# Attention operands as two fp16 parts instead of three bf16 parts, and the second pair's norm first in L1

### What does this kernel compute?

```python
x = x + L0(_gn(x))    # 3x3 conv, weights mixed for each image from 4 experts
x = x + L1(_gn(x))    # 3x3 conv in 4 channel groups, 2-bit weights, 8-bit quantised partial sums
x = x + L2(_gn(x))    # 2-D DCT
x = x + L3(_gn(x))    # attention:
    xs = groupnorm(x) * gn_w + gn_b                      # tokens
    q, k, v = split(xs @ w_proj.T + b_proj)
    attn = softmax(einsum('bihk,bjhk->bijh', q, k) * DK**0.5, axis=j)
    h = einsum('bjhk,bijh->bihk', v, attn) @ w_out.T + b_out
    return h * sigmoid(h) + xs
```

### What does the change do?

q and k are scaled by a power of two each, taken from a bound on their size (the absolute weights times the largest value that a normed input can reach, the greatest over the rows, by small operations on ScalarE, TensorE and VectorE beside L0 and in L1), and split in two fp16 parts. The stack has all four products on 64 rows, plus two rows for the maxima, which are scaled by 2**-15 against rows of 2**15. The exponential takes the scales back. A split has one subtraction instead of two and one rounding copy instead of two for each of q and k; stores go from six to four a pair, loads from seven to four an image with the rows of ones. In L1 the root and the high part of the second pair come ahead of the quantisations, its low part ahead of the clips, and 10 idle matmuls stand before L1.

```diff
-ROWS_L, ROWS_ALL = DK * 7, DK * 7 + 2
+ROWS_L, ROWS_ALL = DK * 4, DK * 4 + 2
...
-        q_parts = part([128, 3, T], BF16)
-        k_parts = part([128, 3, T], BF16)
+        q_parts = part([128, 2, T], F16)
+        k_parts = part([128, 2, T], F16)
...
-        WARM = {"before the taps": 12, "before L0": 8, "before L2 of the second pair": 10, "before q and k": 8}
+        WARM = {"before the taps": 12, "before L0": 8, "before L1": 10, "before L2 of the second pair": 10, "before q and k": 8}
...
+        def stack(eng, p, im):
+            q, k = (to[2 * p + im][0:ROWS_L].rearrange("p h t -> p (h t)") for to in (qs, ks))
+            for part in range(2):
+                eng.dma_start(k[part:ROWS_L:2], k_dram[p, im, :, part].unsqueeze(1).to_broadcast([DK, 2, NH * T])
+                              ).then_inc(s_stack[2 * p + im], 16)
+            eng.dma_start(q, q_dram[p, im].rearrange("d n t -> (d n) t").unsqueeze(1).to_broadcast([2 * DK, 2, NH * T])
+                          ).then_inc(s_stack[2 * p + im], 16)
...
             roots("10")
             high(0)
+            roots("11")
+            high(1)
...
                 for u in range(2 * NG):
-                    if (p, u) == (0, 2):
-                        roots("11")
-                    if (p, u) == (0, 4):
-                        high(1)
...
                             nc.scalar.activation(probs[f % 2][:, 2 * pair:2 * pair + 2, 0:Q_COLS[c]],
-                                                 two(2 * place, Q_COLS[c]), ACT.Exp
+                                                 two(2 * place, Q_COLS[c]), ACT.Exp, scale=exp_scale[:, 0:1]
                                                  ).then_inc(s_taken, 1)
...
-            for p in range(NP):
-                l0(p)
-
+            l0(0)
+            bound_spread()
+            l0(1)
+
+            keep_clock(WARM["before L1"])
             pe.wait_ge(s_w1_quantised, 1)
...
+            def scales():
+                dve.wait_ge(s_bound_spread, 1)
+                link(v.tensor_scalar(qk_scale[:, :], ps[:, 7, 0:2], LEAST, None, ALU.max))
+                link(v.reciprocal(qk_scale[:, :], qk_scale[:, :]))
+                whole_scale = qk_scale[:, :].bitcast(I32)
+                link(v.tensor_scalar(whole_scale, whole_scale, EXPONENT, None, ALU.bitwise_and))
+                link(v.tensor_scalar(qk_scale[:, :], qk_scale[:, :], QK_RANGE, None, ALU.mult))
...
                 for u in range(2 * NG):
-                    if (p, u) == (0, 2):
+                    if (p, u) == (0, 0):
                         low(1)
+                    if (p, u) == (0, 5):
+                        scales()
...
-            def rests():
+            def split():
                 for of in range(2):
                     full(of)
-                for of, (wide, to) in enumerate(((q32, q_parts), (k32, k_parts))):
-                    dve.wait_ge(s_taken, of + 1)
-                    v.tensor_tensor(rest[of][:, :], wide[:, :], to[:, 0, :], ALU.subtract).then_inc(s_rest_low, 1)
-
-
-            def lows():
-                for of, to in enumerate((q_parts, k_parts)):
-                    dve.wait_ge(s_mid, of + 1)
-                    v.tensor_tensor(to[:, 2, :], rest[of][:, :], to[:, 1, :], ALU.subtract).then_inc(s_rest_low, 1)
+                for of, (wide, parts) in enumerate(((q32, q_parts), (k32, k_parts))):
+                    dve.wait_ge(s_biased, of + 1)
+                    dve.wait_ge(s_high_part, of + 1)
+                    v.tensor_tensor(parts[:, 1, :], wide[:, :], parts[:, 0, :], ALU.subtract).then_inc(s_low_part, 1)
```

More of the change, by code:

```diff
@@ L59 @@
 QN, QP, QW = -128.0, 127.0, 3.0
-F32, BF16, F16, I16 = mybir.dt.float32, mybir.dt.bfloat16, mybir.dt.float16, mybir.dt.int16
+NORMED = 40.0
+assert NORMED**2 > 2 * T
+QK_RANGE = 2.0**13
+MAX_UNIT = 2.0**15
+assert DK * QK_RANGE**2 <= MAX_UNIT**2
+LEAST = 1e-6
+EXPONENT = 0x7F800000
+F32, F16, I16, I32 = mybir.dt.float32, mybir.dt.float16, mybir.dt.int16, mybir.dt.int32
 ALU = mybir.AluOpType
@@ L123, in build @@
         table_loaded = sb("table_loaded", [128, 1])
-        ones_rows = sb("ones_rows", [16, 2 * NH * T // 16], BF16)
-        q_bias = sb("q_bias", [128, 1])
+        ones_rows = sb("ones_rows", [16, 2 * NH * T // 16], F16)
+        size_w = sb("size_w", [128, 2 * 128])
+        size_b = sb("size_b", [128, 2])
+        size_gn = sb("size_gn", [128, 2])
+        reach = sb("reach", [128, 1])
+        bound = sb("bound", [128, 2])
+        bound_top = sb("bound_top", [2, 1])
+        bound_diag = sb("bound_diag", [2, 2])
+        ones2 = sb("ones2", [2, 128])
+        qk_scale = sb("qk_scale", [128, 2])
+        qk_bias = sb("qk_bias", [128, 2])
+        exp_scale = sb("exp_scale", [128, 1])
         half_b_out = sb("half_b_out", [128, 1])
@@ L200, in build @@
         row_t = [part([TT, NT, 128]) for _ in range(2)]
-        qs = [part([128, NH, T], BF16) for _ in range(4)]
-        ks = [part([128, NH, T], BF16) for _ in range(4)]
+        qs = [part([128, NH, T], F16) for _ in range(4)]
+        ks = [part([128, NH, T], F16) for _ in range(4)]
         vs = [part([KT, NKT, NH, 2 * DK]) for _ in range(4)]
@@ L210, in build @@
         k32 = part([128, T])
-        rest = [part([128, T]) for _ in range(2)]
-        q_parts = part([128, 3, T], BF16)
-        k_parts = part([128, 3, T], BF16)
+        q_parts = part([128, 2, T], F16)
+        k_parts = part([128, 2, T], F16)
         mx = [part([128, 2, NM]) for _ in range(2)]
@@ L216, in build @@
         mx_all = part([128, UNITS0 + 1])
-        mx_high = part([128, UNITS0 + 2], BF16)
+        mx_high = part([128, UNITS0 + 2], F16)
         mx_split = part([128, 2 * UNITS0 + 2])
-        negm = part([2 * UNITS0 + 2, 128], BF16)
+        negm = part([2 * UNITS0 + 2, 128], F16)
         probs = [part([KT, NH, Q_COLS[1]]) for _ in range(2)]
@@ L287, in build @@
         s_biased = sem("s_biased")
-        s_mid = sem("s_mid")
-        s_rest_low = sem("s_rest_low")
+        s_high_part = sem("s_high_part")
+        s_low_part = sem("s_low_part")
+        s_sizes = sem("s_sizes")
+        s_bound_sum = sem("s_bound_sum")
+        s_bound = sem("s_bound")
+        s_bound_turned = sem("s_bound_turned")
+        s_bound_top = sem("s_bound_top")
+        s_bound_diag = sem("s_bound_diag")
+        s_bound_spread = sem("s_bound_spread")
+        s_scales = sem("s_scales")
         s_stack = [sem(f"s_stack{n}") for n in range(B)]
         s_minus_max = [sem(f"s_minus_max{c}") for c in range(2)]
-        s_stored = [[sem(f"s_stored_{of}{part}") for part in range(3)] for of in "qk"]
+        s_stored = [sem(f"s_stored_{of}") for of in "qk"]
         s_score = sem("s_score")
@@ L340, in place_of @@
             return 2 if n == 1 else 0
-        def full_count(n):
-            return 2 * (n // 3) + n % 3 + 1
         LATE_PRODUCTS = {5: 3, 10: 4, 15: 5}
@@ L352, in at_ring, with n_taken @@
             return len(FIRST) + sum(len(list(ring(t))) for t in range(s)) + list(ring(s)).index(what)
+        def n_taken(n):
+            return n - len(FIRST) + NP + 1
         BANK_ACC, BANK_MAX, MAX_BANKS = 4, 5, 3
@@ L410, in build @@
         EARLY_CHUNKS, EARLY_BANK, EARLY_BANKS = 2 * LEAD + 1, 2, 6
-        STACK_DMAS = 7
+        STACK_DMAS = 4
         def n_pool(s):
@@ L432, in nth_stats, with store_part @@
             return list(STATS).index(name) + 1
[L436 to L466, removed]
+        def stack(eng, p, im):
[5 more added lines that the diff above has]
+                          ).then_inc(s_stack[2 * p + im], 16)
+        def store_part(eng, p, part, of):
+            eng.wait_ge((s_high_part, s_low_part)[part], 2 * p + of + 1)
+            to = (q_dram, k_dram)[of][p, :, :, part].rearrange("i d (h t) -> (i d) h t", h=NH)
+            eng.dma_start(to, (q_parts, k_parts)[of][:, part, :]).then_inc(s_stored[of], 16)
         @block.sync
@@ L514, in _ @@
             for p in range(NP):
-                store_parts(sp, p)
-                for of, part in np.ndindex(2, 2):
-                    sp.wait_ge(s_stored[of][part], 16 * (p + 1))
+                for part, of in np.ndindex(2, 2):
+                    store_part(sp, p, part, of)
+                for of in (1, 0):
+                    sp.wait_ge(s_stored[of], 32 * (p + 1))
                 if p == 0:
[L519 to L525, removed]
+                    for im in range(2):
+                        stack(sp, p, im)
                     minus_max(0)
@@ L552, in l3_dma @@
                 if s < 2:
-                    for late in (False, True):
-                        stack(sp, 1, s, late)
+                    stack(sp, 1, s)
                 if s >= 1:
@@ L592, in _ @@
             last.then_inc(s_zeros, 1)
-            nc.gpsimd.memset(ones_rows[:, :], 1.0).then_inc(s_ones_rows, 1)
+            nc.gpsimd.memset(ones_rows[:, :], MAX_UNIT).then_inc(s_ones_rows, 1)
             for a in split1:
@@ L615, in _ @@
                 pool.wait_ge(s_pool_sums, p + 1)
```

(128 more changed lines are left out.)

### What did one profiled run look like?

How to read it: one execution, slowest core, us unless ns; L and a number is a source line. 1 busy time by engine, 2 the same in 40 slices (tenths; PEclk the granted TensorE clock), 3 DMA queues, 4 the chain that set the end, 5 groups by cost and what they waited for, 6 DMA issues and landing times.

```text
span 264.7 us, 4123 instructions; the slowest of 8 cores (262.1 to 264.7 us)
## 1 busy us (share of the span) xinstructions
PE 213.5 (81%) x1502; PEld 99.4 (38%) x1502; DVE 187.3 (71%) x482; ACT 138.6 (52%) x199; POOL 28.4 (11%) x35
## 2 busy tenths in 40 slices
PE   0299994989895864685599999999999999989751
PEld 0196431444575663234233333332333333322110
DVE  4579975345568658599788789898899876823236
ACT  1259210674531352133555667666775665978562
POOL 7000000000030200228000000000020020700200
PEclk9999997799998867597979999999999999999995
DMA  6910007676000049910503700066700620007301
GB/s 163 283 45 4 0 2 114 95 116 92 4 7 2 30 152 195 203 28 3 183 1 67 148 1 2 2 141 86 24 2 4 22 13 1 2 5 23 71 1 61
DMA packets 7916, 15.89 MB, mean 60 GB/s; under 512 B 2552, under 2 KB 6072, under 8 KB 7768
## 3 DMA queue, kind: packets, MB, share of 16 engines
q1 hardware_dynamic: 7896, 15.62, 32.8%
HBM read 8.87 MB, written 3.21 MB: 46 GB/s over the span
## 4 chain that ended last, share of the span: by engine, by line
PE 48%; DVE 23%; issue 10%; DMA 8%; ACT 4%; SPq 3%; POOL 2%; POOLq 1%; DVEq 0%; ACTq 0%
PE ps L1034 23%; PE ps L1134 10%; PE ps L962 4%; DVE arena L1538 3%; DMA par<-par_in 3%; DVE arena L1534 3%; DMA arena<-k_dram 3%; PE ps L977 2%; DMA arena<-arena 2%; PE ps L1129 2%; DVE arena L1395 2%; SPq L454 1%; PE ps L903 1%; DVE bn L1271 1%; PE ps L1028 1%
## 5 line engine op out<-in xcount | busy, mean ns | idle before, releaser
L1538 DVE TENSOR_REDUCE arena<-ps 128x1 f32<-128x392 f32 x164 | 84.3, 560 | 14.2 <-PE ps L1034 13.4
L853 ACT ACTIVATE arena<-ps 128x768 f32<-128x768 f32 (+1 forms) x96 | 75.3, 823 | 36.3 <-PE ps L1034 35.8
L1034 PE MATMUL ps<-arena 112*128 112x392 bf16 (+2 forms) x384 | 82.8, 344 | 11.1 <-DMA arena<-k_dram 6.2
L1034 PEld LDWEIGHTS ps<-arena 112*128 112x128 bf16 (+1 forms) x384 | 32.4, 100 | 72.9 <-DVE arena L1538 28.6
L1134 PE MATMUL ps<-arena 128*32 128x400 f32 (+1 forms) x384 | 41.4, 503 | 0.3 <-ACT arena L853 0.3
L962 PE MATMUL ps<-arena 96*128 96x392 f16 x96 | 20.5, 371 | 5.2 <-DMA arena<-arena 4.5
L735 ACT ACTIVATE arena<-ps,arena 128x784 int16<-128x784 f32 x16 | 14.5, 914 | 14.4 <-PE ps L962 13.7
L1534 DVE TENSOR_REDUCE arena<-ps 128x2 f32<-128x784 f32 x18 | 16.4, 967 | 4.3 <-PE ps L1034 4.3
L666 ACT ACTIVATE root<-tot 128x1 f32<-128x1 f32 (+1 forms) x8 | 1.6, 202 | 30.6 <-DVE tot L1287 30.6
L639 POOL TENSOR_TENSOR arena<-arena 128x784 f32<-128x784 f32 x3 | 5.5, 1843 | 104.6 <-DMA arena<-arena 104.6
L935 PE MATMUL ps<-arena 128*64 128x392 f32 x96 | 16.3, 494 | 0.2 <-issue 0.2
(11 more groups left out here) (155 smaller groups left out, 214.7 us busy)
## 6 DMA issues: line engine op xcount, KB each, us to landing
arena<-arena SPq DMA_DIRECT2D x32, 84.2 KB, 2.6
arena<-k_dram SPq DMA_DIRECT2D x8, 196.0 KB
arena<-q_dram SPq DMA_DIRECT2D x8, 196.0 KB
q_dram<-arena SPq DMA_DIRECT2D x6, 196.0 KB, 2.1
k_dram<-arena SPq DMA_DIRECT2D x6, 196.0 KB, 2.2
arena<-k_dram SPq DMA_DIRECT2D x4, 294.0 KB
arena<-q_dram SPq DMA_DIRECT2D x4, 294.0 KB
arena<-w_in SPq DMA_DIRECT2D x1, 1152.0 KB, 13.0
```

The source lines that it names most:

```text
L853: nc.scalar.activation(probs[f % 2][:, 2 * pair:2 * pair + 2, 0:Q_COLS[c]], two(2 * place, Q_COLS[c]), ACT.Exp).then_inc(s_taken, 1)
L1034: return nc.tensor.matmul(to[0:rows, :], stationary, moving, start=start, stop=stop)
L1538: v.tensor_reduce(mx[img % 2][:, c, unit:unit + 1], ps[:, max_bank(n + c), 0:CH], AX.X, ALU.max).then_inc(s_max_taken, 1)
```

### What were the times without the change?

| | us |
|---|---|
| three runs | 265.95, 274.32, 272.58 (median 272.58) |
| profiled execution, own time | 266.51 |
| its span, slowest core (all cores 262.1 to 264.7) | 264.7 |
| TensorE busy | 213.5 (81%) |
| VectorE busy | 187.3 (71%) |
| ScalarE busy | 138.6 (52%) |
| GpSimd busy | 28.4 (11%) |
| mean granted clock of the slowest core | 0.930 |

### Faster or slower?

The kernel now needs 34.5% more time.

The changed kernel takes 358.32 us (median, 355.96 to 360.2) against 272.97 us before; the ratio is 1.345, with a 95% interval of 1.338 to 1.352. It is slower by a third. The median of before is above its profiled execution of 266.51 us because disturbed runs are in it; the ratio leaves such runs out.

The account below looks back on a forecast made before the run. It took the last half, from 136 us, as bound by TensorE at clock 0.99, with gains in waits before it: 266.5 - 2.7 (L1) - 3.7 (stacks) - 0.6 (less traffic and POOL work) + 0.3 (bound) = 259.8 us, range 255 to 266.5.

Parts of the forecast that it names:

- The step that failed: Attention from 136 us on: going from 114 to 66 rows and bf16 to fp16 takes nothing off TensorE's time.
- The danger that was named: First maximum matmuls: a denser start leaves TensorE at half clock through some 36, costing 6.5 us; kernel ends at 266 us.
- The gain in L1: L1: second pair's root and high part ahead of the quantisations let its copies begin about 3 us earlier; gain 2.7 us.
- The gain at the stacks: First maximum matmul's wait for q and k stacks: smaller stacks arrive sooner, VectorE's norms limit the gain to 3.7 us.
- Costs that were put down as small: Bound's small operations cost perhaps 0.3 us on VectorE's front chain; the exponential's scale falls in ScalarE's slack.

### Why was the prediction wrong?

**The step that failed.** The forecast said 259.8 us. It held that going from 112 and 114 contraction rows to 64 and 66 leaves the attention as it was, its clock of 0.99 with it. It argued from matmuls of 96 and of 112 rows, and put down no cost for the clock of the scores. Per matmul at the same clock it was right: six of 64 rows took 1.15 us while the clock was still full, and six of 112 rows took 1.16 us when the changed kernel had 48 rows of zeros added. What the step left out, and the main cause of the 358.32 us, is that the granted clock hangs on the rows. With 64 and 66 rows it was 0.50 from before 136 us to about 313 us, while TensorE was busy without a gap, and a round of sixteen matmuls took 4.59 instead of 2.21 us. By an estimate from these two rounds, those 177 us hold work that takes 177 x 2.21 / 4.59 = 85 us at full clock: 92 us lost.

**That this is the main cause is shown in both directions.** With 48 rows of zeros added to the changed kernel, and nothing else, it took 266.18 instead of 358.32 us. With the stack of the kernel before cut from 112 to 64 rows, still bf16, with neither scales nor the new order, it took 359.86 us in one run. The number format is no part of it, nor are the data: the zeros count like values. By what the rows act on the clock was not seen.

**The rows decide whether the clock comes back.** The clock also falls in the kernel with the rows of zeros, after a pause of TensorE. On core 0 of both kernels TensorE waits about 2 us for VectorE ahead of the first scores and the clock falls to half. With 112 and 114 rows it was full again at 136 us; with 64 and 66 it stayed at half until about 310 us. Once it was back, the 64 and 66 rows did not bring it down: on the slowest core it was 0.99 on average from 313 to 341 us. This is read from the traces; no run changes the pauses alone.

**Time of a matmul and clock of the array.** The Trainium skill's page "TensorE: Matmul & The Clock Gate" says in the section "Why this matters for your kernels" that a single matmul with 32 contraction rows takes the same time as one with 128. The traces agree for the time of one matmul at a given clock (1.15 against 1.16 us for six, with 64 and 112 rows), but for the kernel the rows mattered, since the clock followed them. The Trainium skill's same page, Part 1, "What's actually happening", has the clock set by how busy TensorE has recently been, full after sustained work. Here TensorE was busy 124 of 124 us at 0.50 with 64 and 66 rows and 114 of 124 us at 0.99 with 112 and 114, so busy time as the profile counts it did not decide it; the measurement decides.

**The danger that was named.** The forecast's strongest way to no gain was half clock through some 36 of the first maximum matmuls, 6.5 us. The mechanism was near, but both its cause (a denser start) and its size (a few dozen matmuls, then full clock again) were wrong: with 64 and 66 rows the clock did not come back in 177 us of matmuls without a pause.

**The gain in L1, forecast at 2.7 us.** The forecast let TensorE wait for the shifted copies until 56.49 us, but the row that it read shows 0.75 us of waiting there, so most of the 2.7 us was not in that wait. The wait did go: the second pair's high part ran at 45.35 instead of 51.80 us. But ScalarE now takes that high part ahead of the first quantisation, which slips from 45.68 to 46.24 us, and TensorE, two units ahead, waits 1.98 us for it. With the warm matmuls the clock no longer fell at 43.5 us; it fell at about 47 us, at the end of that wait, and stayed at half for nearly 7 us. The first pair's sums started at 59.06 us, before at 58.59. The kernel with the rows of zeros shows two cases side by side. On its core 0 the clock fell as it did here. On its core 1 it stayed at 1.00 through L1 and the same sums started at 55.39 us, on core 1 of the kernel before at 56.44: 1.1 us sooner. With the old order put back and the warm matmuls taken out of that kernel the time was 265.8 against 266.18 us: worth nothing on the metric.

**The gain at the stacks, forecast at 3.7 us.** The first reduction of maxima came 2.2 us sooner (106.83 instead of 109.06 us), straight behind the second pair's norms, as was said. The missing 1.5 us are those norms: they ended 0.8 us later than before instead of 0.7 sooner, and 0.5 us of that delay stood already in L1 (59.06 against 58.59 us). On the slowest core of the kernel with the rows of zeros this gain is then lost between the maxima: its clock was 0.53 from 108 to 114 us, and the fp32 product of the second pair, 1.48 us before, took 2.82. The first exponential started at 129.49 us, before at 129.82. On its core 1 it started at 122.29 us, 5.0 us sooner than on core 1 of the kernel before, and that core took 257.7 instead of 262.1 us: 4.4 us, where the forecast had summed to 6.7. Over all runs the mean span of a core was 260.9 us against 263.0. So a part of the small gains is real, most of all on a core whose clock holds through L1; the forecast took all of it for all eight cores.

These are the spans and clocks of two cores of the changed kernel with 48 rows of zeros, and the stretch from 34 to 62 us of its core 0 and its core 1 in this order (us, PE, PEld, DVE, ACT, POOL, PEclk, DMA share, GB/s):

```profile
core 0: 265.0 us, clock 0.930
core 1: 257.7 us, clock 0.960
```

```profile
34.00:62.00 28.00, 25.50 (x148) 12.90 (x146) 14.56 (x51) 11.61 (x15) 0.00 (x0) 0.88 0.66 100
...
34.00:62.00 28.00, 25.30 (x169) 13.16 (x166) 16.53 (x55) 13.39 (x17) 0.00 (x0) 1.00 0.66 99
```

**Costs that were put down as small.** The bound's operations cost VectorE's front chain nothing (the first residual addition of L0 came at 33.26 us, before at 33.62), where 0.3 us had been allowed. The exponential with a scale from a tile takes 0.91 instead of 0.82 us, and as forecast it hides: with the rows of zeros TensorE's busy time from 136 to 260 us is that of before to 0.1 us.

### What carries over to other kernels?

Here a smaller contraction made no matmul shorter, and it kept TensorE at half clock for everything around it: 64 and 66 rows instead of 112 and 114 cost 92 us of 358, and filling the stack with zeros gave them back. When a change shrinks the rows of a stage bound by TensorE, read the granted clock of that stage first, and put a zero-padded run beside it before giving the change up. When the slowest of several cores sets the time, a gain that only holds where the clock stays up is not a gain: look at all cores, not at the mean.

### What did the runs show of the hardware that was not expected?

- The granted clock stayed at 0.50 for about 177 us with TensorE busy all the time, at 64 and 66 contraction rows in turn with ones of 128. With 80 and 82 rows, in one run, the spans of the cores ran from 262.9 to 277.8 us and their mean clocks from 0.930 to 0.873, and a clock that had fallen took some 30 us to come back on the slowest. With 96 and 98 rows, in one run, the clock was 1.00 from 160 to 240 us, and with 112 and 114 it was 0.99 from 136 to 260. Whether rows count one by one or in steps was not measured.
- From 100 us on, in the traces with 64 and 66 rows (fp16 and bf16), with 80 and 82 and with 112 and 114, the clock fell on no core without a pause of TensorE before it. The rows made the difference in how long it stayed down: on core 0 until 136 us with 112 and 114 rows and until about 310 us with 64 and 66, after the same pause of 2 us.
- Rows of zeros count for the clock as rows of data do: 266.18 us with 48 of them, 358.32 without.
- An exponential of 128x768 or 128x800 out of PSUM takes 913 ns on average with its scale read from a tile of 128x1, and 823 without; in the kernel before with its stack cut to 64 rows, without the scale and at the same half clock as the changed one, it is 825, so this is not the clock's doing. The Trainium skill's page "ScalarE: Activation LUTs" ("What ACT_TABLE_LOAD costs") puts about 93 ns on each such operand; the 90 ns here agree.
